# Routing inversion of two mixture-of-experts layers: BF16 one-hot tables, split token numbers, merged placing

## What was changed

The tables become BF16. The token number, 100 t + s, is split into t (0 to 15) and s (0 to 99): the high table is made once in F32, multiplied by t on VectorE and by s on GpSimd, the two results lie beside each other, and one product gives both sums. VectorE puts them together at the end in two instructions, where it was one copy. The comparison that makes the low table comes last and in two halves, and TensorE waits for each half by itself. The placing of layer 0 treats both choices in one instruction each, and the casts of the iotas come ahead of it.

```diff
--- before.py
+++ after.py
@@ -189,8 +189,8 @@
         self.before = sb("before", [S, 2 * N])
         self.above = sb("above", [S, self.HALF], BF16)
         self.counts = sb("counts", [S, 2, 2, B])
-        self.trash, self.r1, self.r2 = sb("trash", [P, 1]), sb("r1", [S, B]), sb("r2", [S, B])
-        self.temps = sb("temps", [S, 5, B])
+        self.trash, self.r = sb("trash", [P, 1]), sb("r", [S, 2, B])
+        self.temps = sb("temps", [S, 5, 2, B])
 
     def use(self, ph, weights):
         self.ps, self.weights = ph.ps("psR", [P, 2, 512]), weights
@@ -222,26 +222,25 @@
 
     def place(self, v, step, slots, place):
 
-        weights = self.weights
-        t0, t1, t2, t3, rank = (self.temps[:, k, :] for k in range(5))
-        for k, r in enumerate((self.r1[:], self.r2[:])):
-            step.then(v.tensor_tensor(rank, self.counts[:, 0, k, :], self.counts[:, 1, k, :], ALU.add))
-
-            step.then(v.tensor_scalar(t1, rank, float(HALF0), None, ALU.is_ge))
-            step.then(v.scalar_tensor_tensor(place[:, 0, k, :], t1, -float(HALF0), rank, ALU.mult, ALU.add))
-            step.then(v.scalar_tensor_tensor(t2, r, -2.0, t1, ALU.mult, ALU.add))
-            step.then(v.tensor_scalar(t3, rank, float(CAP0), 2.0 * E0, ALU.is_ge, ALU.mult))
-            step.then(v.scalar_tensor_tensor(place[:, 1, k, :], t2, 2.0 * E0, t3, ALU.add, ALU.add))
-
-            step.then(v.tensor_scalar(t0, r, -float(CAP0), float(E0 * CAP0), ALU.mult, ALU.add))
-            step.then(v.tensor_tensor(t0, t0, rank, ALU.add))
-            step.then(v.tensor_scalar(t1, rank, float(CAP0), None, ALU.is_lt))
-
-            step.then(v.tensor_scalar(t0, t0, self.trash[0:S, :], None, ALU.subtract))
-            step.then(v.tensor_tensor(t0, t0, t1, ALU.mult))
-            step.then(v.tensor_scalar(t0, t0, self.trash[0:S, :], None, ALU.add))
-            step.then(v.tensor_copy(slots[:, k, :], t0))
-            step.then(v.tensor_tensor(weights[:, k, :], weights[:, k, :], t1, ALU.mult))
+        weights, r = self.weights, self.r[:]
+        t0, t1, t2, t3, rank = (self.temps[:, k] for k in range(5))
+        step.then(v.tensor_tensor(rank, self.counts[:, 0], self.counts[:, 1], ALU.add))
+
+        step.then(v.tensor_scalar(t1, rank, float(HALF0), None, ALU.is_ge))
+        step.then(v.scalar_tensor_tensor(place[:, 0], t1, -float(HALF0), rank, ALU.mult, ALU.add))
+        step.then(v.scalar_tensor_tensor(t2, r, -2.0, t1, ALU.mult, ALU.add))
+        step.then(v.tensor_scalar(t3, rank, float(CAP0), 2.0 * E0, ALU.is_ge, ALU.mult))
+        step.then(v.scalar_tensor_tensor(place[:, 1], t2, 2.0 * E0, t3, ALU.add, ALU.add))
+
+        step.then(v.tensor_scalar(t0, r, -float(CAP0), float(E0 * CAP0), ALU.mult, ALU.add))
+        step.then(v.tensor_tensor(t0, t0, rank, ALU.add))
+        step.then(v.tensor_scalar(t1, rank, float(CAP0), None, ALU.is_lt))
+
+        step.then(v.tensor_scalar(t0, t0, self.trash[0:S, :], None, ALU.subtract))
+        step.then(v.tensor_tensor(t0, t0, t1, ALU.mult))
+        step.then(v.tensor_scalar(t0, t0, self.trash[0:S, :], None, ALU.add))
+        step.then(v.tensor_copy(slots[:], t0))
+        step.then(v.tensor_tensor(weights[:], weights[:], t1, ALU.mult))
 
 
 def setup_phase(core):
@@ -1343,7 +1342,7 @@
         gate_b = ph.sb("gate_b", [S, E])
         if layer == 0:
             trash_i = ph.sb("trash_i", [P, 1], I32)
-            trash, before, wT, hotT, r1, r2 = ranking.trash, ranking.before, ranking.wT, ranking.hotT, ranking.r1[:], ranking.r2[:]
+            trash, before, wT, hotT, r1, r2 = ranking.trash, ranking.before, ranking.wT, ranking.hotT, ranking.r[:, 0, :], ranking.r[:, 1, :]
 
             turned = ph.sb("turned", [P, 5, 2, S], BF16)
             rest = ph.sb("rest", [P, 2, S])
@@ -1527,10 +1526,14 @@
     LO, HI = slot_shape(layer)
     with Phase(core, f"invert{layer}") as ph:
         lo_i, lo_row = ph.sb("lo_i", [S, P], I32), ph.sb("lo_row", [S, P])
-        id_i, ids = ph.sb("id_i", [S, B], I32), ph.sb("ids", [S, B])
-        hot_lo, hot_hi = ph.sb("hot_lo", [S, 2 * B, LO]), ph.sb("hot_hi", [S, 2 * B, HI])
+        t_i, ts = ph.sb("t_i", [S, B], I32), ph.sb("ts", [S, B])
+        s_i, ss = ph.sb("s_i", [S, 1], I32), ph.sb("ss", [S, 1])
+        hot_lo = ph.sb("hot_lo", [S, 2 * B, LO], BF16)
+        hot_hi, hot_ts = ph.sb("hot_hi", [S, 2 * B, HI]), ph.sb("hot_ts", [S, 2 * B, 2, HI], BF16)
+        tiles = ph.sb("tiles", [P, HI])
         psI = ph.ps("psI")
-        ints, steps, hot_ready, found, stored = (ph.sem(n) for n in ("ints", "steps", "hot_ready", "found", "stored"))
+        ints, steps, hi_ready, lo_ready, t_ready, s_ready, s_row, found, stored = (ph.plain(n) for n in (
+            "ints", "steps", "hi_ready", "lo_ready", "t_ready", "s_ready", "s_row", "found", "stored"))
         with nc.Block() as block:
             if layer == 1:
                 @block.sync
@@ -1542,31 +1545,43 @@
             @block.gpsimd
             def _(pool):
                 pool.iota(lo_i[:], [[1, P]], base=0, channel_multiplier=0).then_inc(ints, 1)
-                pool.iota(id_i[:], [[S, B]], base=0, channel_multiplier=1).then_inc(ints, 1)
+                pool.iota(t_i[:], [[1, B]], base=0, channel_multiplier=0).then_inc(ints, 1)
+                pool.iota(s_i[:], [[0, 1]], base=0, channel_multiplier=1).then_inc(ints, 1)
+                pool.wait_ge(hi_ready, 1)
+                pool.wait_ge(s_row, 1)
+                pool.tensor_scalar(hot_ts[:, :, 1, :], hot_hi[:], ss[:, 0:1], None, ALU.mult).then_inc(s_ready, 1)
 
             @block.vector
             def _(dve):
                 v = nc.vector
                 step = Steps(dve, steps)
+                dve.wait_ge(ints, 3)
+                v.tensor_copy(ss[:], s_i[:]).then_inc(s_row, 1)
+                step.then(v.tensor_copy(lo_row[:], lo_i[:]))
+                step.then(v.tensor_copy(ts[:], t_i[:]))
                 if layer == 0:
                     ranking.place(v, step, slots, place)
-                dve.wait_ge(ints, 2)
-                step.then(v.tensor_copy(lo_row[:], lo_i[:]))
-                step.then(v.tensor_copy(ids[:], id_i[:]))
                 lo, hi = (place[:, j].rearrange("p k t -> p (k t)") for j in range(2))
-                v.tensor_tensor(hot_lo[:], spread(lo_row[:, 0:LO], 2 * B), bcast(lo, LO), ALU.is_equal).then_inc(hot_ready, 1)
-                step.then(v.tensor_tensor(hot_hi[:], spread(lo_row[:, 0:HI], 2 * B), bcast(hi, HI), ALU.is_equal))
+                v.tensor_tensor(hot_hi[:], spread(lo_row[:, 0:HI], 2 * B), bcast(hi, HI), ALU.is_equal).then_inc(hi_ready, 1)
+                dve.wait_ge(hi_ready, 1)
                 for k in range(2):
-                    h = hot_hi[:, k * B:(k + 1) * B, :]
-                    v.tensor_tensor(h, h, bcast(ids[:], HI), ALU.mult).then_inc(hot_ready, 1)
+                    half = slice(k * B, (k + 1) * B)
+                    v.tensor_tensor(hot_ts[:, half, 0, :], hot_hi[:, half, :], bcast(ts[:], HI), ALU.mult).then_inc(t_ready, 1)
+                for k in range(2):
+                    half = slice(k * B, (k + 1) * B)
+                    v.tensor_tensor(hot_lo[:, half, :], spread(lo_row[:, 0:LO], B), bcast(lo[:, half], LO), ALU.is_equal).then_inc(lo_ready, 1)
                 dve.wait_ge(found, 1)
-                step.then(v.tensor_copy(tokens[0:LO, 0:HI], psI[0:LO, 0:HI]))
+                step.then(v.tensor_copy(tiles[0:LO, :], psI[0:LO, 0:HI]))
+                step.then(v.scalar_tensor_tensor(tokens[0:LO, 0:HI], tiles[0:LO, :], float(S), psI[0:LO, HI:2 * HI], ALU.mult, ALU.add))
 
             @block.tensor
             def _(pe):
-                pe.wait_ge(hot_ready, 3)
+                pe.wait_ge(t_ready, 2)
+                pe.wait_ge(s_ready, 1)
                 for j in range(2 * B):
-                    last = nc.tensor.matmul(psI[0:LO, 0:HI], hot_lo[:, j, :], hot_hi[:, j, :], start=j == 0, stop=j == 2 * B - 1)
+                    pe.wait_ge(lo_ready, j // B + 1)
+                    last = nc.tensor.matmul(psI[0:LO, 0:2 * HI], hot_lo[:, j, :], hot_ts[:, j].rearrange("p a h -> p (a h)"),
+                                            start=j == 0, stop=j == 2 * B - 1)
                 last.then_inc(found, 1)
 
 
```

## The program it belongs to

```python
# layer 0: 16 experts, each takes its 250 best of the tokens that chose it
scores = softmax(logits, -1) + gate_b
_, topi = top_k(scores, 2)
weights = take_along_axis(logits, topi, axis=-1)
wm = where(assigned, w_tok, -inf)
vals, idx = top_k(wm, capacity)          # capacity = 250
xs = flat[idx]; y = swiglu(xs, ...) * where(valid, vals, 0)
out = zeros_like(flat).at[idx].add(y)
...
# layer 1: 8 experts, top 2, no capacity
topk_vals, topk_idx = top_k(logits, 2)
topk_w = softmax(topk_vals, axis=-1)
for e in range(8): out = out + expert(flat, e) * sum(where(topk_idx == e, topk_w, 0))[:, None]
```

## The kernel as it stood

| | before |
|---|---|
| median of three runs | 2091.57 us |
| the profiled execution's own time | 2090.06 us |
| its span | 2088.2 us |
| PE busy | 1634.7 us (78%) |
| PEld busy (weight loads) | 1328.9 us (64%) |
| DVE (VectorE) busy | 1289.6 us (62%) |
| ACT (ScalarE) busy | 1019.8 us (49%) |
| POOL (GpSimd) busy | 907.6 us (43%) |
| mean granted TensorE clock | 0.898 of full speed |

### Profiler output for the unedited kernel

One profiled execution on the slowest core, in us unless ns is written; L12 is line 12 of the kernel. 1 busy time (PEld: TensorE's weight loads), 2 busy tenths in 40 slices (PEclk: granted clock), 3 DMA queues, 4 the chain that ended last, 5 costly groups with the idle time before them and its releaser, 6 DMA issues. The chain is left out here.

```text
span 2088.2 us, 44734 instructions
## 1 busy us (share of the span) xinstructions
PE 1634.7 (78%) x15006; PEld 1328.9 (64%) x15006; DVE 1289.6 (62%) x3146; ACT 1019.8 (49%) x2430; POOL 907.6 (43%) x900
## 2 busy tenths in 40 slices
PE   1899997369965886048999999999999537988940
PEld 1777775357755876036777777777777427888940
DVE  3577777556654664555566656666555447888855
ACT  1577775232204554046666666656665306666620
POOL 1555551110004452545456644565453106666634
PEclk9899999579978999569999999999999658999985
DMA  2100000120005663310000000000000015555622
GB/s 64 32 26 26 26 19 2 40 66 1 0 0 158 193 180 114 107 48 15 9 9 9 10 15 9 9 9 16 9 2 2 1 38 201 209 191 185 204 91 69
DMA packets 72525, 125.81 MB, mean 60 GB/s; under 512 B 16894, under 2 KB 52458, under 8 KB 67242
## 3 DMA queue, kind: packets, MB, share of 16 engines
q1 hardware_dynamic: 54890, 63.07, 9.9%
q0 software_dynamic: 17472, 60.60, 8.9%
HBM read 108.95 MB, written 14.64 MB: 59 GB/s over the span
## 5 line engine op out<-in xcount | busy, mean ns | idle before, releaser
L1159 DVE CUSTOM_DVE_ANT_0 L_xattn_wq<-attn_psS,attn_off 100x361 f32<-100x361 f32 x256 | 135.6, 530 | 222.6 <-PE attn_psS L1018 222.5
L1106 ACT ACTIVATE L_xattn_wo<-L_xattn_wq,attn_least 100x361 f32<-100x361 f32 x256 | 153.0, 598 | 135.1 <-DVE attn_least L1159 134.3
L1285 POOL TENSOR_TENSOR attn_rms<-attn_rms,minus_half 128x16 f32<-128x16 f32 (+1 forms) x64 | 186.6, 2915 | 5.3
L692 ACT ACTIVATE attn_probs<-attn_masked,attn_least 100x361 f32<-100x361 f32 x256 | 151.5, 594 | 22.8 <-DVE attn_least L739 14.9
L739 DVE CUSTOM_DVE_ANT_0 attn_masked<-attn_psS,attn_off 100x361 f32<-100x361 f32 x256 | 121.0, 525 | 14.4 <-PE attn_psS L593 14.4
L745 DVE COPY attn_probsT<-attn_psT 128x300 f32<-128x300 f32 x224 | 96.3, 465 | 54.0 <-PE attn_psT L603 54.0
L448 PE MATMUL experts_ps<-experts_xsT_high,experts_w_high 128*128 128x256 f32 x320 | 98.9, 309 | 35.6 <-ACT experts_whole L1883 24.9
L1024 PEld LDWEIGHTS attn_psT<-identity,L_xattn_wo 100*128 100x128 f32 (+1 forms) x768 | 80.8, 151 | 68.9 <-issue 65.7
L1915 DVE TENSOR_TENSOR experts_hid_low<-experts_whole,experts_hid_high 128x256 fp32r<-128x256 f32 (+1 forms) x224 | 96.5, 431 | 38.9 <-ACT experts_hid_high L1879 33.5
L1165 DVE COPY attn_probsT<-attn_psT 128x300 f32<-128x300 f32 x256 | 119.4, 466 | 1.3 <-PE attn_psT L1024 1.2
L1902 DVE TENSOR_TENSOR experts_w_low<-experts_w_raw,experts_w_high 128x2048 fp32r<-128x2048 f32 x40 | 91.6, 2297 | 41.4 <-ACT experts_w_high L1866 41.3
(11 more groups left out here) (360 smaller groups left out, 5559.7 us busy)
## 6 DMA issues: line engine op xcount, KB each, us to landing
experts_ew_raw<-in_L_ffn_ew_dram SPq DMA_DIRECT2D x48, 512.0 KB, 4.8
attn_ctx_raw<-in_ctx_dram SPq DMA_DIRECT2D x32, 361.0 KB, 3.0
results_dram<-experts_ys SPq DMA_DIRECT2D x20, 256.0 KB
results_dram<-experts_ys SPq DMA_DIRECT2D x16, 250.0 KB
rows_dram<-x_normed SPq DMA_DIRECT2D x2, 1600.0 KB
shared_w<-in_L_ffn_sw_dram SPq DMA_DIRECT2D x6, 512.0 KB, 6.4
x_tokens<-in_x_dram SPq DMA_DIRECT2D x1, 1600.0 KB
out_dram<-x_tokens SPq DMA_DIRECT2D x4, 400.0 KB
```

Source lines behind the costliest of these rows:

```text
L692: nc.scalar.activation(probs[:, i % 8, :], masked[:, i % 4, :], ACT.Exp, bias=least[:, q, h:h + 1], scale=-1.0, accum_out=total[:, q, h:h ...
L1106: nc.scalar.activation(probs[:, i % 4, :], masked[:, i % 2, :], ACT.Exp, bias=least[:, h:h + 1], scale=-1.0, accum_out=total[:, h:h + 1]). ...
L1159: nc.vector.tensor_tensor_reduce(masked[:, i % 2, :], psS[i % 2][0:S, 0:KEYS], off[:, b % 2, :], 1.0, 3e38, ALU.add, ALU.min, least[:, h:h ...
L1285: pool.tensor_tensor(rms[0:rows, t, :], rms[0:rows, t, :], core.half[0:rows, 0:HEADS], ALU.pow).then_inc(rms_ready, 1)
```

## On the chip

The edit saved 0.65% of the run time.

The changed kernel takes 2078.88 us (median of six runs, 2073.66 to 2080.95), the kernel before 2092.56 us in the same runs (2084.49 to 2097.26). The ratio is 0.9935, with a 95% interval of 0.9913 to 0.9956: faster by about 13.7 us, where 24 were forecast. The time lies above the range of 2060 to 2077 us.

The account below looks back on a forecast made before the run. The prediction took the two inversions as serial stretches of VectorE and TensorE work ahead of the experts' barrier. Savings of 13 us in layer 0 and 11 us in layer 1 sum to 24 us, giving 2068 us, range 2060 to 2077.

Parts of the forecast that it names:

- one for one: Both inversions: serial stretches ahead of the experts' barrier, so time saved there, 24 us, comes fully off the end.
- the 24 of the sum: Both inversions together: 13 us saved in layer 0 and 11 us in layer 1, giving 2068 us.
- The inversion of layer 0: Stretch from 600.0 to 627.3 us, forecast to end at 614.4, saving about 13 us.
- The placing: Layer 0 inversion: 28 small steps of 6.1 us become 14 at 0.23 us, about 3.2 us.
- the second sixteen products: Layer 0 inversion: TensorE products in BF16, the only ones behind the comparison, some 2.5 us.
- the first half of the comparison: Layer 0 inversion: part of VectorE's comparison, which stays at 4.33 us in total, cut in two.
- The inversion of layer 1: Stretch from 1691.0 us, forecast to end near 1702 instead of 1712.9, saving 11 us.
- the low comparison: Layer 1 inversion: VectorE's comparison making the low table, put at 4.4 us.
- The last sixteen products: Layer 1 inversion: TensorE's products behind the comparison, put at 2.5 us.
- GpSimd's product by s: Inversions: takes about as long as GpSimd's subtraction of 1,024 elements, 2.4 us, hidden behind 3.5 us of VectorE work.
- The store beside the inversion of layer 1: Layer 1 inversion: 19 GB/s left to move after 1700, lands at about the same time, takes little back.
- The way to the slower side: Both inversions: GpSimd's multiplication costs ten times its subtraction, 24 and 29 us; total about 2114 us; chance of slower 0.02.

## Review

### Why the prediction was wrong

**The main cause.** The forecast was that what the two inversions lose comes off the end one for one, because the experts' phase begins only behind the barrier at their end; that the code of those phases also moves, and can get slower by it, had no term. The inversions lost 22.4 us, nearly the 24 of the sum, but only 13.7 came off. The larger part of the rest, 7.0 us, is two loops of batch-norm statistics in layer 1, in phases that the change does not touch: it shortened VectorE's program by 12 instructions ahead of them, and at the new place each of their passes takes 0.71 us instead of 0.49. With 12 empty instructions put in for those that had gone, and nothing else, both loops ran at 0.49 us again and the kernel took 2069.56 us, inside the forecast range, 0.9904 of the kernel before instead of 0.9935. With 116 empty instructions and nothing else in the kernel before, both loops ran at 0.71 to 0.73 us and the kernel took 2099.19 us, 1.0042 of it. The place of the code is enough in both directions. What in the sequencer makes the place count stays open.

**The inversion of layer 0: 13 us forecast, 13.0 measured.** The placing, which turns ranks into slots, has 14 of its 28 steps left, at the 0.23 us expected; the second sixteen products took 1.9 us for the 2.5 expected, and the first half of the comparison that makes the low table 3.08 us for 2.2. The size was right partly because two errors cancel.

**The inversion of layer 1: 11 us forecast, 9.4 measured.** The mis-sized term is the low comparison, put at 4.4 us as before; its two halves took 5.10 and 2.28 us. The last sixteen products, 1.25 us for the 2.5 expected, gave part of that back. The prediction took GpSimd's product by s to run beside VectorE for nothing, and at 2.4 us. It took 3.87 us in layer 0 and 4.81 in layer 1, and the comparison was slow while it ran. With the product on ScalarE the halves took 2.23 and 2.28 us each and the inversions 13.5 and 10.2 us. The Trainium skill, "SBUF — State Buffer", section "Who interferes with whom", says that a VectorE instruction with two SBUF inputs contends with a GpSimd instruction that reads SBUF, and calls the ports that the two share an exclusive lock. The trace agrees with the contention, but not with a lock that GpSimd keeps for the whole of its instruction: VectorE's second product by t, issued behind GpSimd's, took 0.69 us in layer 0 like the one before it, and the first half of the comparison, which started 2.7 us ahead of the end of GpSimd's product there, ended 0.35 us behind it, though it takes 2.23 alone. In layer 1 it came nearer to a lock: started 3.4 us ahead of that end, the half ended 1.7 us behind it, with 2.28 alone.

**GpSimd's first gather, +1.5 us.** The change adds three instructions to GpSimd's program in the inversion of layer 0. Behind the barrier ahead of the combining of layer 0, where the experts' rows are gathered, GpSimd now fetches instructions first, and issues the gather 2.4 us behind the barrier instead of 0.9. With 125 more empty instructions on GpSimd, which make the shift 128, it was 0.9 us again, and no such fetch stood there. At the end of the program the 1.5 us are within the scatter. The Trainium skill, "Runtime: NRT & Kernel Launch", section "Instruction fetch mechanics", has the sequencer fetch its instructions in blocks of 16 KiB while it runs the ones before, at a cost that is mostly hidden. Here it was not hidden: a packet of 8,192 bytes of an instruction queue started 0.4 us behind the barrier, and the gather came 2.0 us behind that. The trace has two such queues: one moved 98 packets and 1.61 MB, 16.4 KB each, which agrees with the Trainium skill's block, and the one of this fetch 65 packets and 0.53 MB, 8.2 KB each, which does not.

**TensorE's clock at the start of the experts, about 1.4 us.** Both kernels begin the first expert's products at the lower level (0.50 granted, 1.2 of 2.4 GHz). These rows are the stretches from there, with the granted clock in the third column from the right, first before the change (products from 644.0), then after (from 627.9).

```profile
646.00:648.00 2.00, 2.00 (x16) 2.00 (x15) 0.42 (x1) 0.49 (x2) 1.25 (x1) 0.77 0.90 328
```

```profile
632.00:634.00 2.00, 2.00 (x11) 2.00 (x11) 0.59 (x2) 0.56 (x2) 0.00 (x0) 0.51 0.71 185
634.00:636.00 2.00, 2.00 (x20) 2.00 (x19) 1.08 (x3) 0.78 (x2) 0.00 (x0) 1.00 0.26 90
```

The clock rises 3 us behind the first product before, 6 us behind it after, and the second expert's activations come 14.0 us behind the first's instead of 12.6. With the 12 empty instructions it was 14.0 again, with 4 of them and 125 on GpSimd 13.7, with the product on ScalarE 12.9, so it is not fixed by the change. Why it rises late stays open; the inversion's products, which end some 16 us earlier, took 13.7 us of TensorE before and 3.8 after, at the lower level in both.

**The sum.** 22.4 - 7.0 - 1.5 - 1.4 = 12.5 us, with 13.7 measured (the interval of the ratio is 9 to 18 us). Scatter between executions, 2084 to 2097 us of the same kernel before, is wider than each of the two small terms, so at the end of the program only the loops are shown; the two others are read from the traces.

**The rest of the forecast.** The store beside the inversion of layer 1 was through before 1696 us, ahead of the last products, so it did not set the end. The way to the slower side, GpSimd's multiplication at ten times its price, did not come: it was 1.6 times the 2.4 us of the row that it was sized from, for the same 1,024 elements.

### What to carry to other kernels

A change in straight code moves all code behind it, and short loops can change speed by it, here two with one small instruction a pass and by nearly half, without a line of theirs being touched. When the local gain is there and the total is not, compare the kernels stage by stage and look for "issue" as a releaser where the kernel before has none; some empty instructions in an idle stretch of that engine show whether it is the place, and give the time back. And an operation handed to GpSimd beside VectorE isn't free: here it held up VectorE's comparison by 0.85 and 2.8 us. ScalarE, idle at that place, did the product of layer 1 in 1.36 us instead of 4.81 and held up nobody.

### What the runs showed of the hardware that was not expected

A loop of five VectorE instructions takes 0.49 or 0.71 to 0.73 us a pass, by its place in the engine's program alone; per pass about 0.1 us is lost behind the backward branch and about 0.115 us at one step inside the loop, which is another step in each of the two loops. In layer 1 it was fast at instructions 1745, 3545, 1737 and 3537 of the built program, and slow at 1733, 3533, 1861 and 3661. Shifts of 128 and the distance of 1800 between the two loops leave the speed as it is, shifts of 4 and 12 change it, and 8 instructions is the smallest power of two that fits these eight places as a period. It is not the whole rule: the loop at instruction 1373 in layer 0 is fast, with the same remainder by 8, and by 16, as slow ones; 32 would fit it too. Whether the period is longer, or the built program's numbers drift from the loaded one's over that distance, wasn't tried. The step inside the loop that is slow speaks for a drift: it lies ahead of instructions 1736 and 1864, both multiples of 8, in the first loop, but ahead of 3534 and 3662 in the second. A loop that is cut by a boundary every 8 instructions would fit both if the numbers drift by two between them; that is a reading, not shown.

BF16 products with weights of 128 columns followed each other at 0.067 us in layer 1, those with 125 columns at 0.107 us in layer 0, both at a granted clock of 0.50 and although the first are wider in the other operand (80 columns against 64). It was so with GpSimd's product and with ScalarE's. No run changes the width alone.
